# Two-layer AdaLN network: 18 unread matmuls ahead of the first expert turn, and scattered rows loaded by two queues

**Trace summary.** One profiled execution on the slowest core, in us unless ns is written; L12 is line 12 of the kernel. 1 busy time (PEld: TensorE's weight loads), 2 busy tenths in 40 slices (PEclk: granted clock), 3 DMA queues, 4 the chain that ended last, 5 costly groups with the idle time before them and its releaser, 6 DMA issues.

```text
span 1125.0 us, 22107 instructions
## 1 busy us (share of the span) xinstructions
PE 1006.5 (89%) x8268; PEld 475.0 (42%) x8268; DVE 839.2 (75%) x1538; ACT 783.2 (70%) x1108; POOL 289.6 (26%) x296
## 2 busy tenths in 40 slices
PE   9846777798988789999999999999999999977994
PEld 6512223698954222332223222322233222247993
DVE  3599998426746789999999999999999995082213
ACT  3653433265545679999999999999999999821221
POOL 0078891674526300000000000000000000007762
PEclk9969998899989889999999999999999999988996
DMA  3055531754142221011110111011100100038623
GB/s 110 1 172 201 193 134 56 254 164 130 43 169 99 89 63 36 10 28 36 36 28 10 36 36 35 4 35 36 36 11 26 36 4 5 4 113 251 191 76 128
DMA packets 57973, 87.91 MB, mean 78 GB/s; under 512 B 26240, under 2 KB 28664, under 8 KB 57484
## 3 DMA queue, kind: packets, MB, share of 16 engines
q1 hardware_dynamic: 51694, 75.52, 21.6%
q0 software_dynamic: 4544, 9.32, 2.8%
q10 hardware_dynamic: 1630, 1.67, 0.5%
HBM read 73.10 MB, written 12.94 MB: 76 GB/s over the span
## 4 chain that ended last, share of the span: by engine, by line
PE 68%; DVE 12%; issue 8%; DMA 4%; ACT 4%; POOL 2%; SPq 1%; ACTq 0%; POOLq 0%; DVEq 0%
PE psum L987 24%; PE psum L973 22%; PE psum L1101 6%; PE psum L1121 4%; PE psum L977 2%; DVE tile_max L2060 2%; DVE ssm_h L1776 2%; PE psum L1081 1%; PE psum L817 1%; ACT hid L1422 1%; DMA q_stack<-max_parts 1%; PE psum L797 1%; POOL h0T L1505 1%; DVE ssm_g L1785 1%; PE psum L782 1%
## 5 line engine op out<-in xcount | busy, mean ns | idle before, releaser
L1360 ACT ACTIVATE probs<-psum 128x1024 f32<-128x1024 f32 x512 | 505.4, 1041 | 15.8 <-PE psum L977 4.8
L2060 DVE TENSOR_REDUCE tile_max<-psum 128x1 f32<-128x512 f32 x720 | 456.7, 685 | 28.0 <-PE psum L973 26.4
L973 PE MATMUL psum<-k_stack,q_stack 62*128 62x512 bf16 x994 | 311.2, 397 | 11.4 <-DMA q_stack<-q_dram 8.1
L987 PE MATMUL psum<-probs,v_head 128*32 128x256 f32 (+1 forms) x3840 | 320.4, 406 | 0.7 <-ACT probs L1360 0.4
L977 PE MATMUL psum<-q_stack,k_stack 64*128 64x512 bf16 x1024 | 302.6, 384 | 4.8 <-DMA q_stack<-max_parts 4.4
L973 PEld LDWEIGHTS psum<-k_stack,q_stack 62*128 62x128 bf16 x994 | 92.3, 110 | 245.5 <-DVE tile_max L2060 116.0
L1557 POOL TENSOR_TENSOR max_parts<-row_max,no_shift 128x8 bf16<-128x8 f32 x32 | 6.4, 200 | 538.2 <-DVE row_max L2036 538.2
L987 PEld LDWEIGHTS psum<-probs,v_head 128*32 128x32 f32 x3840 | 75.7, 108 | 154.4 <-issue 105.8
L1101 PE MATMUL psum<-x_cols,w1r 128*128 128x128 f32 (+1 forms) x624 | 81.8, 286 | 9.6 <-ACT hid L1422 4.6
L1101 PEld LDWEIGHTS psum<-x_cols,w1r 128*128 128x128 f32 x624 | 76.2, 199 | 12.5 <-ACT hid L1422 5.5
L1505 POOL TENSOR_TENSOR h0T<-dtuT,ssm_b 128x1024 f32<-128x1024 f32 x32 | 76.9, 2415 | 16.4 <-DVE ssm_h L1776 7.3
(11 more groups left out here) (289 smaller groups left out, 1070.0 us busy)
## 6 DMA issues: line engine op xcount, KB each, us to landing
w1r<-w SPq DMA_DIRECT2D x78, 256.0 KB, 3.6
ssm_b<-bc_dram SPq DMA_DIRECT2D x32, 512.0 KB, 4.1
k_stack<-k_dram SPq DMA_DIRECT2D x60, 120.0 KB
w_held<-w SPq DMA_DIRECT2D x16, 256.0 KB, 4.9
w1r<-y_dram SPq DMA_DIRECT2D x16, 256.0 KB, 5.1
q_stack<-q_dram SPq DMA_DIRECT2D x30, 96.0 KB
bc_p<-bc_dram SPq DMA_DIRECT2D x5, 512.0 KB, 5.5
xtok_dram<-x_tok SPq DMA_DIRECT2D x8, 256.0 KB, 2.4
```

Source lines behind the costliest of these rows:

```text
L973: mm(bank, queries, k_stack[rows, u, keys:keys + C], start=True, stop=True).then_inc(s1_ps, 1)
L987: i = mm(psum[32 * j:32 * j + VM, 7, lo:hi], v_head[:, u, kt, :], probs[:, kt % 4, j * C + lo:j * C + hi], start=kt == 0, stop=kt == KT - ...
L1360: f(probs[:, kt % 4, hf * HALF:(hf + 1) * HALF], banks(2 * slot, 2), ACT.Exp, scale=SCALE).then_inc(p_ready, 1)
L2060: v.tensor_reduce(top, bank, AX.X, ALU.max).then_inc(s1_read, 1)
```

**Timings so far.**

- time, median of 3 runs: 1125.94 us (1123.93 to 1129.06)
- time of the profiled execution: 1126.82 us
- its span: 1125.0 us
- busy in the span: PE, DVE, ACT, POOL: 1006.5, 839.2, 783.2, 289.6 us
- chain that ended last, share of the experts' matmuls (L1101, L1121, L1081): 6%, 4%, 1%
- chain that ended last, share of DMA: 4%
- granted TensorE clock in 1009 to 1015, 1015 to 1019, 1019 to 1024, 1024 to 1029 us: 1.00, 0.62, 0.62, 1.00
- granted TensorE clock in 200 to 206, 206 to 211, 211 to 216, 216 to 221 us: 1.00, 0.60, 0.72, 1.00
- moved by DMA in 206 to 211, 1015 to 1019, 1019 to 1024 us: 235, 249, 307 GB/s

**Reference program.**

```python
    logits = jnp.einsum('nc,ec->ne', xf, router_w)          # xf: 2048 x 128
    top_w, top_i = jax.lax.top_k(jax.nn.softmax(logits, axis=-1), 2)
    top_w = top_w / jnp.sum(top_w, axis=-1, keepdims=True)
    comb = jnp.einsum('nk,nke->ne', top_w, jax.nn.one_hot(top_i, 8, dtype=xf.dtype))
    h = jax.nn.gelu(jnp.einsum('nc,ech->enh', xf, w1), approximate=False)
    y = jnp.einsum('enh,ehc->enc', h, w2)
    out = jnp.einsum('ne,enc->nc', comb, y)
...
x = x + gb * ffn(layernorm(x) * (1 + cb) + sb)
```

**Change tried.** 18 unread matmuls, each 128 x 128 by 512 columns in bf16, stand between the wait for `rows_ready` and the first `turn`, in both layers. The eight loads of `y_in` are shared: SyncE issues the four with `n` = 1, and ScalarE, at the start of `weigh`, the four with `n` = 0. Both wait for `put` first, and all still count into `chunk_in`.

```diff
--- before.py
+++ after.py
@@ -626,6 +626,14 @@
                 eng.dma_start(q_stack[lo + 2 * PAIRED:lo + 2 * PAIRED + HD, 0, cols], q_dram[0:HD, 0, side, hf]).then_inc(first_q_in[hf], 16)
                 eng.dma_start(q_stack[lo + 2 * PAIRED + HD:lo + MAIN, 0, cols], q_dram[0:LOW, 1, side, hf]).then_inc(first_q_in[hf], 16)
 
+        def load_rows_back(eng, layer, n):
+
+            eng.wait_ge(put, 16 * (layer + 1) * ITEMS)
+            for c in range(NC):
+                tiles = slice(c * TPC, (c + 1) * TPC)
+                rows = y_dram[n * L:(n + 1) * L].rearrange("(p t) d -> p t d", p=128)
+                eng.dma_start(y_in[:, n, tiles, :], rows[:, tiles, :]).then_inc(chunk_in[c], 16)
+
         def store_chunks(eng, h, chunks):
             for j in chunks:
                 eng.dma_start(attnT[h * HD:(h + 1) * HD, j * C:(j + 1) * C], o_sb[32 * j:32 * j + HD, h % 2, :]).then_inc(o_stored[h % 2], 16)
@@ -746,12 +754,7 @@
                         before, at = divmod(n - W_RING, ITEMS)
                         sp.wait_ge(hidden_ps, before * NU + at // 2 + 1)
                     sp.dma_start(w1r[:, k, :], w1_all[bass.ds(e, 1)].rearrange("o p f -> (o p) f")).then_inc(w1_in[k], 16)
-                sp.wait_ge(put, 16 * (layer + 1) * ITEMS)
-                for c in range(NC):
-                    for n in range(2):
-                        tiles = slice(c * TPC, (c + 1) * TPC)
-                        rows = y_dram[n * L:(n + 1) * L].rearrange("(p t) d -> p t d", p=128)
-                        sp.dma_start(y_in[:, n, tiles, :], rows[:, tiles, :]).then_inc(chunk_in[c], 16)
+                load_rows_back(sp, layer, 1)
 
             ssm_inputs()
             sparse(0)
@@ -1146,6 +1149,7 @@
                 pe.wait_ge(tok_copied, TILES * (layer + 1))
                 busy(psum[:, 7, :], 10)
                 pe.wait_ge(rows_ready, layer + 1)
+                busy(psum[:, 7, :], 18)
                 turn(0)
                 up(0)
                 turn(1)
@@ -1440,6 +1444,7 @@
                       ACT.Gelu).then_inc(hidden_ready, 1)
 
             def weigh(layer):
+                load_rows_back(act, layer, 0)
                 act.wait_ge(gates_ready, 2 * layer + 2)
                 for t in range(TILES):
                     if t % TPC == 0:
```

**Forecast.** TensorE was taken to set the pace in the expert stages once tokens arrive, the load of scattered rows at the very end. 2.2 + 1.6 + 0.8 = 4.6 us off 1125.9 gave 1121.3 us, range 1117.8 to 1125.2.

**Effect.** Change in run time: -0.52%.

| | before | after |
|---|---|---|
| time, median | 1126.81 us (1123.93 to 1129.06, 6 runs) | 1121.32 us (1118.29 to 1122.48, 6 runs) |
| ratio | | 0.9948, 95% interval 0.9929 to 0.9967 |
| time of the profiled execution | 1126.82 us | 1119.95 us |
| its span | 1125.0 us | 1117.3 us |
| granted clock over the span | 0.954 | 0.960 |

The median before is of six executions here, three more than the 1125.94 us that the prediction started from. The change makes the kernel 5.5 us faster, about half a per cent. The two profiled executions differ by 7.7 us in span; the 2.2 us beyond the medians are spread between executions. In eight traces the first row numbers come at 201.1 to 205.5 us, though no change lies ahead of them.

What follows compares the result with a forecast made beforehand.

Steps and rivals of the forecast that it cites:

- The matmuls fill the wait, and the first `up` takes 2.0 us: Start of layer 1's experts: 18 matmuls fill about 3.9 us, TensorE should keep full clock, about 2.1 us is left saved.
- 1 and 1.7 us saved less a start 0.4 us late: Layer 1's experts: two turns before the second `up` save about 1 us, the first `up` 1.7, starting about 0.4 late.
- GpSimd caps layer 1 at 1.6 us: Layer 1's scatters: GpSimd waits only 1.89 us before the last pair, 0.30 of it usual, so at most 1.6 pass.
- In layer 0 nothing starts late, worth 2.2 us: Start of layer 0's experts: the new matmuls end within a 3.84 us wait for gathered rows; 2.2 us counted.
- The row loads are limited by transfer, so two queues bring 0.8 us: Layer 1's row loads: 2 MB limited mostly by transfer; two queues start chunks earlier and overlap somewhat better, 0.8 us.
- the loads bring nothing in layer 0: Layer 0's row loads: they end while TensorE is still busy with gates and bias rows, so no gain.

**Why the prediction was right.**

The prediction gave 1121.3 us by a sum of 4.6 us: 2.2 from the start of layer 0's experts, 1.6 from layer 1's, 0.8 from the row loads. Measured were 1121.32 us and 5.5 us. That the time is met to 0.02 us is luck: the gain was larger than the sum, and the six executions before had a higher median (1126.81 us) than the three from which the sum was taken off (1125.94). **The main cause is TensorE's clock at the start of the two expert stages.** With the 18 unread matmuls alone the kernel took 1122.52 us against 1126.4 (ratio 0.9971, 0.9951 to 0.9991); with the two queues alone 1126.48 against 1126.4 (1.0001, 0.9983 to 1.0018). In the trace before, the granted clock was 0.62 after an idle 3.44 us, a mean of time at 1.2 GHz and time at 2.4, and the first 16 `up` matmuls took 3.75 us. After the change it was 1.00, and they took 2.02. The Trainium skill, page "TensorE: Matmul & The Clock Gate", section "HAM oscillation — how this bites in real kernels", describes this: waits for DMA throttle TensorE, and the next matmuls run at half rate. The trace agrees, with 3.75 against 2.02 us.

The steps are judged by eight traces: the kernel before, the change twice, the 18 matmuls alone, nine of them alone, the two queues alone, and the two row loads of each chunk joined into one load on one queue, without and with the 18 matmuls. Distances run from VectorE's step that writes the row numbers of the gathers.

- **The matmuls fill the wait, and the first `up` takes 2.0 us: right.** The second `up` of layer 1 starts 12.5 to 12.6 us after the row numbers in the three traces without the new matmuls, and 10.2 to 11.0 us with 18. So it comes 1.6 to 2.4 us earlier, where 2.1 were predicted. (The prediction's own terms, 1 and 1.7 us saved less a start 0.4 us late, make 2.3 and not 2.1. The slip changed nothing, since it put a cap of 1.6 on layer 1. The first turn came 0.3 us late.)
- **GpSimd caps layer 1 at 1.6 us: right in mechanism, short in size.** Its wait of 1.89 us before the last pair of blocks is gone in the changed kernel, where it issues from the first gather to the last of the 32 block scatters without a pause, 1.24 to 1.28 us apart but for two steps of 1.31 and 1.38. The last of these scatters starts 80.6 us after the row numbers (1089.11 - 1008.50), and in the kernel before 82.2 us after them (1093.35 - 1011.19): 1.6 us. But then the spare items wait until all 32 scatters have landed. That wait was 2.04 to 2.05 us in every trace with 18 matmuls and 2.43 with nine, against 2.53, 2.54 and 3.59 us in those with none. From the row numbers to the first row load, layer 1 takes 93.5 to 93.6 us with 18 matmuls. That is 2.0 us less than in the two kernels in which only the row loads were changed (95.57 and 95.65) and 3.1 us less than in the trace before. Why the last scatter lands sooner with 18 stays open. That GpSimd hasn't paused ahead of it isn't enough of a reason, since it didn't pause with nine either.
- **In layer 0 nothing starts late, worth 2.2 us: the step that failed, though the sum hides it.** In three of four traces with 18 matmuls the 28 unread ones (10 old, 18 new) took 7.7 to 7.9 us instead of 6.2, since the clock fell to half for a few of them while TensorE was busy, and the first turn came 0.6 to 0.9 us later than in the kernels with none. Only the fourth has it on time. From the row numbers to the last spare item's scatter it is 1.5 to 2.3 us shorter all the same.
- **An effect in layer 0 that wasn't in the sum.** At the end of layer 0 stand 32 gate matmuls. They took 5.17, 5.37 and 5.27 us without the unread matmuls, but 3.74 in three traces with some and 5.76 and 5.78 in two. In the window of 304 to 308 us the granted clock was 0.75 before and 0.88 after. In the kernel before it fell to half while they ran, in the kernel after only when they were done. What they are worth shows in the distance from the last spare item's scatter to the second clearing of the key stack, early in the next stage: 28.1 to 28.2 us in the three traces with 3.74, and 29.4 to 29.5 in all five others, whether they took 5.17 or 5.78. So fast gate matmuls gain 1.2 to 1.4 us, and the slowest lose 0.1 us at most against the others. The gate matmuls lie on the chain that ended last in every trace but two of the fast three: there it leads through the row loads (in the trace after, a landing of 6.93 us from 308.62). The trace after has this gain, but it comes and goes between kernels that hardly differ, and the change can't claim it.
- **The row loads are limited by transfer, so two queues bring 0.8 us: the wrong reason.** The 6.68 us that the prediction read as the landing of all eight loads after the last issue are those of the sixth, issued 2.26 us after the first, with which the third chunk is complete. Joining the two loads of a chunk moves the same bytes through one queue with four issues, and with it the third chunk is there 7.33 and 7.38 us after the first issue, against 8.53 to 8.96 with eight issues on one queue and 7.75 to 8.26 with two queues. From its own issue that chunk's last load took 6.42 us to land with joined loads and 6.24 to 6.68 with eight on one queue, so the gain of joining is the earlier issue (0.94 us after the first and not 2.26). Two queues issue it as early (0.88 us) but need 6.84 to 7.35 us to land it. With the matmuls in, joined loads and two queues gave the same ratio on the same chip, 0.9944. The Trainium skill, page "DMA: Bandwidth & Descriptors", section "Issuing engines are not separate DMA queues", says that starting DMAs from several engines only saves the time of issuing them; the joined loads agree with it.
- **The 0.8 us of that term were right for the arrival of the rows, but the end gained 1.3.** From the first issue to the third chunk it took 8.96, 8.53 and 8.66 us in the three traces with eight loads on one queue and 8.26, 7.76 and 7.75 us with two queues: 0.8 us less in the mean. From the first issue to the end of the kernel it was 17.16, 16.80 and 16.10 against 15.74, 15.27 and 15.24 us, 1.3 less. The rest is the clock again. The 32 last turns took 3.83 and 3.88 us in two groups before, with idle time between them, which is half clock: 16 of them took 1.95 us at full clock in layer 0. After, they follow one another and take 6.78 us in one group, so some of them ran at full clock. From the third chunk to the end it is 8.2 to 8.3 us in the kernel before and with 18 matmuls alone, and 7.4 to 7.5 in the six others, the one with nine matmuls and eight loads on one queue among them; so this part isn't tied to the second queue. That the loads bring nothing in layer 0 was right in size: from the last scatter to the clearing of the key stack it is 28.1 us with two queues and 28.2 us with one, in traces whose gate matmuls took the same 3.74 us.

Counted by the traces, then: 1.5 to 2.3 us in layer 0 up to the last scatter, 2.0 in layer 1 up to the row loads, and 1.3 at the end, together 4.8 to 5.6 us, and fast gate matmuls in layer 0 add 1.2 to 1.4 us where they occur. Two measurements of the change gave 5.5 and 6.6 us between medians. The unread matmuls alone account for 3.3 us by time (interval 1.0 to 5.5) and for 3.5 to 4.3 by the traces. How the rest divides between the queues and the clock the times don't settle. Layer 1's token mixer, which nothing here changes, takes 673.8 to 675.3 us between its key stack and the next row numbers, without a pattern by kernel, so differences of a microsecond between whole executions say little.

**What to carry to other kernels.**

Where TensorE waits some microseconds for a first gather and then has small dependent steps to do, the wait costs twice: once as itself, and once as half clock for the work behind it; unread matmuls take away the second part. Don't size them to fill the whole wait at full clock: some of them may run at half clock, take twice as long and hold back the work. Here nine did as much as 18, though in the one trace taken the clock was at half for the first 2 to 3 us of the unread matmuls. Before a load is given a second queue, try to issue it as fewer, larger loads.

**What the runs showed of the hardware.**

- The clock can fall while TensorE is busy. In layer 0 it stood at 0.50 for about 3 us of the unread matmuls in three of four traces with 18, after an idle time of 0.46, 1.80 and 1.84 us a little earlier, and at 1.00 in the fourth, after 0.74 us; 28 took 7.7 to 7.9 us or 6.2. The length of that idle time doesn't tell the cases apart.
- 32 fp32 matmuls with 8 columns took 3.74 us in three traces and 5.17 to 5.78 us in five others, from the same data and at nearly the same place in the kernel.
- Behind the last block scatter of layer 1 GpSimd waited 2.04 to 2.05 us for it to land in the four traces with 18 new matmuls and 2.43 with nine, with no pause ahead of it, and 2.53 to 3.59 us in the three in which it had paused 1.9 us before the last pair.
- Four loads of 512 KB issued in 1.9 us brought 1.5 MB of rows in 7.3 to 7.4 us, where eight loads of 256 KB issued in 3.65 us took 8.5 to 9.0 us. On one queue the last load of the 1.5 MB landed 6.2 to 6.7 us after its own issue either way.
